# A macaron block on eight cores: down weights loaded earlier, fewer warming products, v cleared later, new engine orders

### What is the reference?

```python
# x: (8, 1024, 256); weights of the FFN are int32 in [-127, 127], times 1/127
x = x + 0.5 * ffn(layernorm(x), w_gate, w_up, w_down)    # (silu(x wg^T) * (x wu^T)) wd^T, hidden 768
x = x + attention(layernorm(x), qkv_w, qkv_b, out_w, out_b)
x = x + 0.5 * ffn(layernorm(x), w_gate, w_up, w_down)

# attention, 16 heads of 16, causal and linear
q, k = elu(q) + 1, elu(k) + 1
context = einsum('bhld,bhlde->bhle', q, cumsum(einsum('bhld,bhle->bhlde', k, v)))
norm    = einsum('bhld,bhld->bhl', q, cumsum(k))
output  = (context / (norm + 1e-6)) @ out_w + out_b
```

### Which lines change?

The down weights are issued ahead of the second half of x. The zero products at the start are 19, not 26, and five are put ahead of the first scores. GpSimd clears `v_tok` in two parts, later in its list. The lists of all four compute engines are in another order, and nearly all PSUM banks are other ones. No function other than the lists, `rest_of_constants` and the new `clear_v` is altered.

```diff
-WARM = (26, 2)
+WARM = (19, 2)
 # sync: DMA issues
+            sp.dma_start(wd[:, :, :].bitcast(I32), w_down...).then_inc(w_down_loaded, 16)
             load_x(1)
-            sp.dma_start(wd[:, :, :].bitcast(I32), w_down...).then_inc(w_down_loaded, 16)
 # gpsimd
-                for h in range(2):
-                    for t in range(T):
-                        nc.gpsimd.memset(v_tok[:, h, t], 0.0).then_inc(v_zeroed, 1)
+            def clear_v(h):
+                for t in range(T):
+                    nc.gpsimd.memset(v_tok[:, h, t], 0.0).then_inc(v_zeroed, 1)
 # gpsimd program: rest_of_constants behind lo_of_h(1); clear_v(0) behind lo_of_h(4), clear_v(1)
 # behind lo_of_h(6); add_b_out(0) behind add_states(0), add_b_out(1) behind lo_of_o(5)
 # scalar program, start
+                load_table(ACT.Silu)
                 if split:
                     gate16(0)
-                load_table(ACT.Silu)
                 copy_xt(split, b, 1, 0)
+                copy_xt(split, b, 1, 1)
+                silu_of(b, 0)
                 if split:
                     gate16(1)
-                copy_xt(split, b, 1, 1)
-                if split:
-                    gate16(2)
-                silu_of(b, 0)
 # vector program, start
                 lo_of_xt(split, b, 1, 0)
-                if split:
-                    masks()
                 lo_of_xt(split, b, 1, 1)
+                gate_times_up(split, b, 0)
                 if split:
                     up16(1)
                     up16(2)
-                gate_times_up(split, b, 0)
                 gate_times_up(split, b, 1)
+                if split:
+                    down16()
+                gate_times_up(split, b, 2)
                 ln_stats(b, 2)
-                gate_times_up(split, b, 2)
-                if split:
-                    down16()
 # tensor program, start
-                keep_clock(2, WARM[0])
+                keep_clock(1, WARM[0])
                 transpose_xn(b, 1, 0)
                 keep_clock(4, WARM[1])
+                transpose_xn(b, 1, 1)
                 first_gate(split, b, 0)
-                transpose_xn(b, 1, 1)
                 first_up(split, b, 0)
 # tensor program, attention of the first half, behind down(11), after
+                transpose_k(b, 0, 0)
+                transpose_k(b, 0, 1)
+                keep_clock(0, 5)
+                score(b, 0)
+                denominators(b, 0)
+                project_v(split, b, 0, 1)
+                transpose_xn(b, 4, 0)
+                transpose_inverse(b, 0, 0)
+                transpose_inverse(b, 0, 1)
+                key_value_products(b, 0)
+                transpose_xn(b, 4, 1)
+                past_and_values(b, 0)
+                score(b, 1)
+                project_qk(split, b, 1, 0)
+                project_qk(split, b, 1, 1)
 # tensor program, end
                 gate(split, b, 23)
+                down(split, b, 19)
+                up(split, b, 23)
+                down(split, b, 20)
+                    count_flags()
                 down(split, b, 21)
-                up(split, b, 23)
                 down(split, b, 22)
                 last_down(split, b, 0)
                 last_down(split, b, 1)
 # vector program, end: compare_with_limits behind last_gate_times_up(0), decide between
 # lo_of_last_h(0) and lo_of_last_h(1)
```

More of the change, by code:

```diff
@@ L38 @@
 NL = len(LIMITS)
[L41 to L52, removed]
+XT_BANK = ((0, 1), (0, 7), (3, 0), (4, 6), (6, 5), (6, 4))
+GATE_BANK = (2, 4, 6, 0, 4, 6, 1, 6, 7, 1, 6, 7, 6, 1, 3, 5, 2, 5, 7, 3, 4, 7, 3, 7)
+UP_BANK = (3, 5, 7, 1, 5, 4, 5, 0, 4, 5, 2, 6, 5, 2, 4, 7, 3, 2, 6, 5, 2, 6, 5, 0)
+DOWN_BANK = ((2, 3), (1, 4), (0, 1), (2, 4))
+QK_BANK = ((3, 5, 2, 7), (7, 6, 4, 6))
+V_BANK = ((0, 7), (4, 5))
+KT_BANK = ((3, 6), (6, 7))
+RT_BANK = ((6, 5), (6, 5))
+OUT_BANK = ((5, 5), (7, 6))
+ST_BANK = (7, 6)
+DEN_BANK = (5, 7)
+SC_BANK = ((0, 1, 2, 3), (1, 2, 3, 4), (0, 1, 2, 3), (0, 1, 2, 3), (0, 1, 2, 3), (0, 1, 2, 3), (0, 1, 2, 3), (0,
     1, 2, 3))
-NUM_BANK = (6, 0, 5, 0, 5, 7, 6, 5)
-CHECK_BANK = 0
-WARM = (26, 2)
+NUM_BANK = (0, 7, 7, 4, 4, 7, 4, 0)
+CHECK_BANK = 1
+WARM = (19, 2)
 NS = 2 * KF
@@ L582, in program @@
                 silu_of(b, 8)
+                if split:
+                    hi_of_w(wo, wo16, w_out_loaded)
+                silu_of(b, 9)
+                silu_of(b, 10)
                 hi_of_h(split, b, 7)
-                silu_of(b, 9)
+                copy_xt(split, b, 3, 0)
                 hi_of_h(split, b, 8)
+                copy_xt(split, b, 3, 1)
                 hi_of_h(split, b, 9)
-                silu_of(b, 10)
-                copy_xt(split, b, 3, 0)
-                hi_of_h(split, b, 10)
                 silu_of(b, 11)
                 load_table(ACT.Exp)
-                hi_of_h(split, b, 11)
-                copy_xt(split, b, 3, 1)
+                hi_of_h(split, b, 10)
                 elu_parts(split, b, 0, 0)
                 elu_parts(split, b, 0, 1)
+                hi_of_h(split, b, 11)
+                elu_parts(split, b, 0, 2)
+                elu_parts(split, b, 0, 3)
                 even_q(b, 0, 0)
-                elu_parts(split, b, 0, 2)
+                copy_k(b, 0, 0)
+                copy_k(b, 0, 1)
+                even_q(b, 0, 1)
+                spread_inverse(b, 0)
+                copy_rden(b, 0, 0)
                 copy_xt(split, b, 4, 0)
                 copy_xt(split, b, 4, 1)
-                even_q(b, 0, 1)
-                elu_parts(split, b, 0, 3)
                 elu_parts(split, b, 1, 0)
                 elu_parts(split, b, 1, 1)
-                even_q(b, 1, 0)
                 elu_parts(split, b, 1, 2)
[L606 to L612, removed]
                 copy_rden(b, 0, 1)
@@ L615, in program @@
                 hi_of_o(split, b, 1)
+                even_q(b, 1, 0)
+                elu_parts(split, b, 1, 3)
+                load_table(ACT.Silu)
+                even_q(b, 1, 1)
                 copy_k(b, 1, 0)
+                copy_k(b, 1, 1)
                 hi_of_o(split, b, 2)
                 hi_of_o(split, b, 3)
-                copy_k(b, 1, 1)
                 spread_inverse(b, 1)
@@ L1056, in program @@
                     up16(2)
-                gate_times_up(split, b, 0)
                 gate_times_up(split, b, 1)
-                ln_stats(b, 2)
-                gate_times_up(split, b, 2)
                 if split:
                     down16()
+                gate_times_up(split, b, 2)
+                ln_stats(b, 2)
                 gate_times_up(split, b, 3)
+                gate_times_up(split, b, 4)
                 ln_apply(b, 2, 0)
+                ln_apply(b, 2, 1)
                 if split:
                     biases()
-                ln_apply(b, 2, 1)
-                gate_times_up(split, b, 4)
                 lo_of_xt(split, b, 2, 0)
+                lo_of_xt(split, b, 2, 1)
                 gate_times_up(split, b, 5)
-                lo_of_xt(split, b, 2, 1)
-                lo_of_h(split, b, 5)
                 if split:
                     lo_of_w(0, wqkv, wqkv16)
+                lo_of_h(split, b, 5)
                 gate_times_up(split, b, 6)
-                if split:
-                    lo_of_w(1, wo, wo16)
                 residual(split, b, 0, 0)
                 residual(split, b, 0, 1)
+                ln_stats(b, 3)
                 gate_times_up(split, b, 7)
-                ln_stats(b, 3)
                 gate_times_up(split, b, 8)
-                gate_times_up(split, b, 9)
                 ln_apply(b, 3, 0)
                 ln_apply(b, 3, 1)
+                lo_of_xt(split, b, 3, 0)
+                gate_times_up(split, b, 9)
+                lo_of_xt(split, b, 3, 1)
                 gate_times_up(split, b, 10)
-                lo_of_xt(split, b, 3, 0)
+                if split:
+                    masks()
+                q_or_k(b, 0, 0)
                 gate_times_up(split, b, 11)
+                q_or_k(b, 0, 1)
                 lo_of_h(split, b, 11)
-                lo_of_xt(split, b, 3, 1)
+                v_bank(split, b, 0, 0)
+                q_or_k(b, 0, 2)
+                scan(b, 0, 0)
+                q_or_k(b, 0, 3)
                 residual(split, b, 1, 0)
                 residual(split, b, 1, 1)
+                scan(b, 0, 1)
                 ln_stats(b, 4)
-                v_bank(split, b, 0, 0)
-                q_or_k(b, 0, 0)
+                mask_low(b, 0)
+                reciprocals(b, 0)
                 ln_apply(b, 4, 0)
@@ L1098, in program @@
                 ln_apply(b, 4, 1)
-                q_or_k(b, 0, 1)
+                mask_high(b, 0)
                 lo_of_xt(split, b, 4, 0)
-                q_or_k(b, 0, 2)
+                mask_states(b, 0)
                 lo_of_xt(split, b, 4, 1)
-                scan(b, 0, 0)
-                q_or_k(b, 0, 3)
-                scan(b, 0, 1)
-                q_or_k(b, 1, 0)
[L1107 to L1117, removed]
+                normalise(split, b, 0)
```

(227 more changed lines are left out.)

169 lines of the change are left out of this document (68 added, 101 removed).

### Where does the old version spend its time?

One profiled execution on the slowest core, in us unless ns is written; L12 is line 12 of the kernel. 1 busy time (PEld: TensorE's weight loads), 2 busy tenths in 40 slices (PEclk: granted clock), 3 DMA queues, 4 the chain that ended last, 5 costly groups with the idle time before them and its releaser, 6 DMA issues.

```text
span 148.4 us, 3323 instructions; the slowest of 8 cores (144.3 to 148.4 us)
## 1 busy us (share of the span) xinstructions
PE 131.8 (89%) x1286; PEld 84.0 (57%) x1286; DVE 119.9 (81%) x248; ACT 70.4 (47%) x122; POOL 56.8 (38%) x78
## 2 busy tenths in 40 slices
PE   6996996999998996699999999979999999999810
PEld 2343534665566763365787778846764766565500
DVE  6947999988994996977979968999759858997630
ACT  4174445764449379549962414112426743344400
POOL 2015579303577057661220682021504850363000
PEclk9999999999999999879999999999999999999985
DMA  4899971000000000000000000000000000210031
GB/s 140 192 285 284 123 185 66 4 0 0 0 4 2 0 2 0 0 4 0 0 4 7 0 4 0 4 0 4 0 4 0 0 0 4 87 54 0 2 108 49
DMA packets 4836, 6.03 MB, mean 41 GB/s; under 512 B 464, under 2 KB 3792, under 8 KB 4816
## 3 DMA queue, kind: packets, MB, share of 16 engines
q1 hardware_dynamic: 4816, 5.77, 15.2%
HBM read 4.72 MB, written 1.05 MB: 39 GB/s over the span
## 4 chain that ended last, share of the span: by engine, by line
PE 71%; DVE 13%; issue 4%; ACT 4%; POOL 3%; DVEq 0%; POOLq 0%
PE ps L1201 24%; PE ps L1291 11%; PE ps L1270 10%; PE ps L1206 6%; PE ps L1388 5%; PE ps L1412 4%; PE ps L1219 2%; PE ps L1350 2%; PE ps L1406 2%; DVE stats L735 2%; POOL xr L354 2%; ACT xT L473 2%; PE ps L1340 1%; DVE wu L675 1%; DVE xn L722 1%
## 5 line engine op out<-in xcount | busy, mean ns | idle before, releaser
L375 POOL TENSOR_TENSOR hT<-h,hT 128x512 f16<-128x512 f32 x19 | 22.5, 1184 | 23.5 <-ACT hT L487 23.0
L1291 PE MATMUL ps<-wd,hT 128*128 128x256 f16 x184 | 23.6, 273 | 1.9 <-DVE wd L679 1.3
L1270 PE MATMUL ps<-xT,wg 128*128 128x512 f16 x92 | 23.6, 379 | 0.0
L1201 PE MATMUL ps<-xT,wu 128*128 128x512 f16 x92 | 23.6, 379 | 0.0
L1291 PEld LDWEIGHTS ps<-wd,hT 128*128 128x128 f16 x184 | 17.8, 98 | 8.6 <-issue 1.8
L487 ACT ACTIVATE hT<-h 128x512 f16<-128x512 f32 x23 | 14.3, 628 | 16.4 <-DVE h L824 16.2
L480 ACT ACTIVATE silu<-ps 128x512 f32<-128x512 f32 x24 | 14.1, 591 | 14.0 <-PE ps L1270 11.2
L824 DVE SCALAR_TENSOR_TENSOR h<-ps,silu 128x512 f32<-128x512 f32 x23 | 15.5, 686 | 4.3 <-PE ps L1201 1.8
L1201 PE MATMUL ps<-xT,wqkv 128*128 128x512 f16 x48 | 12.0, 390 | 2.7 <-ACT elu_r L506 2.7
L1201 PEld LDWEIGHTS ps<-xT,wu 128*128 128x128 f16 x92 | 9.0, 98 | 8.0
L1270 PEld LDWEIGHTS ps<-xT,wg 128*128 128x128 f16 x92 | 8.9, 98 | 8.1 <-DVE xT L813 0.2
(11 more groups left out here) (119 smaller groups left out, 227.6 us busy)
## 6 DMA issues: line engine op xcount, KB each, us to landing
xr<-x SPq DMA_DIRECT2D x4, 256.0 KB, 5.8
wg<-w_gate SPq DMA_DIRECT2D x3, 256.0 KB, 8.0
wu<-w_up SPq DMA_DIRECT2D x3, 256.0 KB, 8.2
wd<-w_down SPq DMA_DIRECT2D x1, 768.0 KB, 10.6
wqkv<-w_qkv SPq DMA_DIRECT2D x1, 768.0 KB, 13.5
out<-xr SPq DMA_DIRECT2D x3, 256.0 KB, 2.3
wo<-w_out SPq DMA_DIRECT2D x1, 256.0 KB, 13.4
out<-xr SPq DMA_DIRECT2D x2, 128.0 KB, 4.2
```

Of the source, the lines that this page charges most:

```text
L375: nc.gpsimd.tensor_tensor(hT16[:, s // KF, s % KF, 1, :], h32[:, n % 2, :], hT16[:, s // KF, s % KF, 0, :], ALU.subtract).then_inc(h_lo_do ...
L1201: last = nc.tensor.matmul(dst, stationary, moving, start=(i == 0), stop=(i == len(terms) - 1))
L1270: last = nc.tensor.matmul(ps[:, GATE_BANK[n], :], stationary, moving, start=(i == 0), stop=(i == len(terms) - 1))
L1291: last = nc.tensor.matmul(dst, part, (wd16 if split else wd)[:, k, :], start=(k == 0 and r == 0 and t % 2 == 0), stop=(k == KF - 1), skip_ ...
```

### What were the times without the change?

| | |
|---|---|
| time before, median of 3 | 149.73 us (149.67 to 150.01) |
| the profiled execution: own time / span of its slowest core | 150.22 / 148.4 us |
| spans of the 8 cores | 144.3 to 148.4 us |
| TensorE products busy | 131.8 us (89%) |
| VectorE busy | 119.9 us (81%) |
| ScalarE busy | 70.4 us (47%) |
| GpSimd busy | 56.8 us (38%) |
| share of TensorE in the chain that ended last | 71% |
| share of VectorE in it | 13% |
| zero products (28) | 9.2 us |

### What was predicted before the run?

The prediction took TensorE to bound the kernel, busy 131.8 of 148.4 us. Start 3.0, down weights 1.1, middle 0.5 and end 0.4 sum to 5.0 us saved, so 144.7 us, range 142.2 to 148.2.

### What happened to the run time?

The changed kernel takes 140.72 us (median of 4, 140.39 to 141.03), the kernel before beside it 149.75 us.

The account below looks back on a forecast made before the run.

Parts of the forecast that it names:

- the middle: Attention: removing the 2.7 us elu wait and about 1.7 us of low clock, against new waits, nets 0.5 us.
- the end: Last products: three down products behind the last up product hide a 0.6 us wait; 0.4 us counted after moved checks.
- The second wait: Attention: the new order stalls, the clock falls again, 6 us lost, giving 151 us; chance of slower 0.09.
- The start: Up to the second pair's low part: fewer zeros, earlier table, joint transposes and shorter up-weight casts save 3.0 us.
- The down weights: TensorE's 1.3 us wait for the cast down weights goes, as they arrive and are cast earlier; 1.1 us counted.

### Why was the prediction wrong: the middle was sized at 0.5 us?

The way was right and the time was not: 144.7 us was forecast with a low end of 142.2, and 140.72 us was measured. The main cause of the 9.0 us is the new order of the lists, which took 6.0 us of idle time out of TensorE and, with the waits, some 1.7 us that products at half clock (1.2 instead of 2.4 GHz) took longer; 1.5 us more are zero products left out, and the real products stayed the same. About half of it lies behind block 7 of the first FFN: the new order of that part alone, with the old start, took 144.62 us where the kernel before took 148.62 us (4.4 us for the median core). The new start alone, with the old order behind block 7, brought 3.2 to 3.7 us for the median of the cores that kept their clock.

**The middle, the step that failed.** The middle is the attention of both halves and what follows up to the last blocks. The prediction set the removed wait of 2.7 us for elu and the low clock of about 1.7 us behind it against waits that it expected in the new order, and netted 0.5 us. The middle brought 3.0 us. The removed part was sized well. Eleven zero products in that wait, with nothing else changed, made 24 products behind it take 4.06 instead of 5.73 us and the kernel 148.0 instead of 149.3 us. The set-off was not. The profile after shows 0.3 us of waiting and 1.24 us of zeros ahead of the first scores, and 0.5 us of waits further on. The prediction also left out a wait of TensorE in the second half's attention, of which 0.3 us are left, and a gap of 0.4 us behind it, which is gone:

```profile
PE ps L1388 <- DVE scores L903: 0.9, 1, 0.9
```

The chain before shows what was overlooked in the first half: TensorE had all its projections in a row and then nothing to do but wait for ScalarE and VectorE to finish elu and the second half's transposed x.

```profile
49.42 6.52 PE ps L1201 x42
...
55.96 0.69 ACT elu_e L504
56.65 0.58 ACT elu_r L506
```

In the chain after, the last five down blocks (n = 7 to 11) of the first half's first FFN stand between and behind those projections, so ScalarE has 4.4 us (0.87 + 3.49) of TensorE work to finish elu behind:

```profile
39.27 6.10 PE ps L1208 x34
45.37 0.87 PE ps L1298 x8
46.24 1.29 PE ps L1208 x6
47.53 3.49 PE ps L1298 x32
```

Taking the two chains by their products, the end of the last down block of the first half comes at 49.42 us before. After, it comes at 51.03 us with 24 products of 512 columns and 12 of 256 of the attention already done, which are 6.5 us, so at 44.5 us like for like: 4.9 us gained up to there. The last product of all ends at 141.15 us before and 132.69 us after, 8.5 us earlier, so all that lies between brought 3.6 us, of which the end is 0.6 and the middle 3.0. That is 2.5 of the 4.0 us by which the forecast was too high. No run takes the new place of the down blocks by itself; that it is what hides elu is read from the two chains.

**The second wait was bought off with zeros.** The prediction feared that the clock would fall again in the attention and priced that at 6 us. Without the five zeros ahead of the first scores the kernel took 143.08 us (median of five) instead of 140.72: the fear had a cause, some 2.4 us in size, and the five products removed it. They cost next to nothing, as they fill a wait: 0.3 us of waiting and 1.24 us of zeros stand where 1.7 us of waiting stood without them. The Trainium skill, page "TensorE: Matmul & The Clock Gate", section "What's actually happening", says that the engine's default is the throttled state and that activity releases it. The traces agree with it in six of eight cores: the same 24 products took 5.7 us behind 2.7 us of idling and 4.1 us behind zeros. In the other two cores they took 4.0 us behind the same idling, so a wait does not always cost the clock.

**The start.** 3.0 us was forecast; the second gate block started at 13.10 instead of 15.18 us, 2.1 us (2.2 us for the median of the eight cores). Seven fewer zeros could not bring more in this core, because TensorE then waited 2.08 us for the normalised x; the other seven cores waited 0.8 us at most. No run takes the fewer zeros and the transposing of both pairs at once apart.

**The down weights.** 1.1 us was forecast for the 1.3 us wait. Between 15 and 27 us TensorE had idled 1.56 us and now idles 0. Two reasons were given, that the weights arrive earlier and that they are cast earlier. The cast did start earlier, at 16.62 instead of 22.38 us, but before it had not waited for the load. It was late in VectorE's list, behind two casts of the up weights that took 3.15 us beside GpSimd's clearing and now take 0.75 us without it. In four kernels with the old start, the ten cores of 32 with an up weights cast of 2.83 us are those that waited 1.3 or 1.4 us for the down weights, one with 1.91 us waited 0.8 us, and the other 21 did not wait. The new VectorE list also puts the cast of the down weights ahead of the layer norm's statistics, and no run takes that, the clearing and the load apart. After the change it is the load that can come late: the cast waits 0.4 us for it in this core, and without the five zeros one core of eight waited 1.1 us for the load and TensorE 0.9 us for the cast.

**Waits left out of the sum.** The first FFN also had waits of 0.3 us for the second half's normalised x and 0.6 us for a low part behind a 2.35 us addition on GpSimd, and both are gone. With 2.1 us of the start and 1.6 us between 15 and 27 us they make 4.6 of the 4.9 us gained up to the last down block, where 4.1 us were forecast for start and down weights.

**The end.** 0.4 us was forecast. The 0.6 us wait is gone, because three down blocks now follow the last up product. A further 0.7 us lies behind the last product (7.2 us before, 6.5 us after); no run tells what it is.

**The slowest core.** The sum was made for one core, but the time is that of the slowest of eight, and the median core gained 8.0 us where the slowest gained 9.2. Before, the cores stood in the order of two losses: 144.3 and 145.2 us where the clock was kept, 145.7 to 146.0 us where it fell, 146.7 us where a wait of 0.8 us for the down weights came on top, and 147.4 and 148.4 us where that wait was 1.3 us.

### What carries over to other kernels?

A wait of TensorE can have two prices, its length and the half clock behind it (2.7 and 1.7 us here): read the product times behind the wait, in several cores, and where the wait can't be filled with real products, a few zeros may pay for themselves (2.4 us for five of them here). Look for leftover products with no waiting consumer, such as the last down blocks here, and put them behind the products that another engine has to digest. When a list is cut or reordered, one step in the wrong place of an in-order engine can cost as much as the whole gain: with GpSimd's power of the third layer norm queued behind one low part the kernel took 149.7 us, and with it ahead 144.62 us.

### What did the runs show of the hardware?

Two VectorE casts of 128x512 int32 to float16 took 0.42 us each in all eight cores when GpSimd was idle, and up to 2.83 us while GpSimd wrote eight 128x512 blocks of zeros. Either engine could be the one held up: where a cast took 2.83 us the eight blocks took 3.75 us, and in a core where the casts took 0.82 and 0.99 us they took 4.31 us. The Trainium skill, page "GPSIMD Engine Reference", section "1. Specifications", says that GpSimd shares its SBUF interfaces with VectorE and that instructions in a 2-port mode or with two SBUF inputs contend. The casts agree with contention; which mode they ran in is not shown, nor why its size differed between cores with the same program.

A wait of one length can cost the clock in one core and not in another. Behind the same wait of 1.7 us, in one execution, the clock fell in four cores (0.89 to 0.94 in the stretch around it) and stayed at 1.00 in four; behind the wait of 2.7 us it fell in six and stayed in two. With eight cores the slowest is one of those that lost it: in the five executions without the zeros whose times were compared it had a mean clock of 0.96 to 0.98, where that of the changed kernel had 0.99 or more.
